# Causal masks of two heads by an index select on GpSimd, the last row in halves, and a new order, in an early-fusion kernel on eight cores

## The chip, the cores and the metric

One Trainium2 chip, all 8 NeuronCores. Each core computes 4 of the 32 rows of the batch, with no traffic between cores. The metric is the device time of one launch in microseconds, that of the slowest core. A core has five engines with instruction queues of their own: TensorE (PE), VectorE (DVE), ScalarE (ACT), GpSimd (POOL) and SyncE (SP, which issues DMAs); they meet only at semaphores.

## The reference, cut to what matters

```python
h = gelu(conv_patches(x) @ W + bias)               # 4 tokens of an image row
h = concat([h, txt], axis=1)                       # [32, 132, 64]
h = h + self_attention(layernorm(h), Wq, Wk, Wv)
h = h + ffn(layernorm(h), ...)

def ffn(x, ...):                                   # nh = ne = 4, d = 16, s = 132
    sx = einsum('bsh,ndh->bnsd', x, hl_w) + hl_b
    pad = sx == 0
    q = einsum('bnsd,neod->bneso', sx, wq)         # four queries (experts) a head
    k, v = einsum('bnsd,nod->bnso', sx, wk), einsum('bnsd,nod->bnso', sx, wv)
    causal = where(tril(ones((s, s))), 0, -inf)
    att = softmax(einsum('bnesd,bntd->bnest', q, k) * d ** 0.5 + causal)
    out = where(pad, 0, einsum('bnest,bntd->bnesd', att, v))
    gs = softmax(einsum('bnsf,nef->bnse', out, gate_w) + gate_b)
    hn = layernorm(einsum('bnsed,bnse->bnsd', out, gs) + sx[arange(nh), arange(nh)])
    fx = concat_heads(hn)
    hx = layernorm(where(fx == 0, 0, fc2(relu(where(fx == 0, 0, fc1(fx))))) + fx)
    return hx * softmax(hx @ fgate_w.T)            # a gate for each head
```

The residual `sx[arange(nh), arange(nh)]` comes from the first four rows of the batch, so every core runs the front part for 8 rows: its own four and the four shared ones.

## The kernel before

The program is written by hand, one block of code for each engine, with semaphore counts in place of barriers. In time it has four parts.

*Front.* Convolution of the image rows (two products a tap group, L1505), layer norm, 64-wide self-attention and the second layer norm, for text and image tokens; the eight rows are taken as two groups, 0 and 1, that share most of the code (`turn`, `scores`, `weigh` and their `tok_` forms). While data are on their way PE runs idle matmuls (`keep_warm`, L1495: 128x512 bf16 of a constant tile into a free bank). How many stand at each place is a number in the tables `WARM`, `FILL1`, `FILL2` and `C_WARM`.

*Projection.* `project(b)` (L1681) makes queries and keys of the expert attention of row b. ACT and DVE split them into three bf16 parts (`high`, `mid` on ACT, `take_rest`, `low` on DVE), and DMAs of SP and POOL stack the parts on partitions (`qstack`, `kstack`), so that one bf16 product of 96 rows gives float32 scores.

*Rows.* For each row b of four, with 4 heads n, keys on partitions and 512 columns (two halves h, 128 queries q, two experts o in a column pair):
- `pass1(b, k)` makes scores with queries on partitions (L1728, L1732), DVE's `row_max` (L1217) takes their maxima, `split_max` splits them into bf16 parts, PE's `turn_max` (L1767) turns them, ACT's `m_out` copies them (L844), and POOL's `send_maxima(b)` (L664) writes them by DMA as three more rows of `qstack`. For the last row four small products subtract the maxima (L1756) in place of that DMA.
- `pass2(b, n)` starts its bank with a mask product, identity times a table of 0 and a large negative number (L1752), and adds the scores with the maxima subtracted (L1758). ACT's `exp_main(b, n)` (L851) writes the exponential to `pT[b % 2]`, which holds four heads.
- `weigh_b(b)` (L1781) multiplies the four heads by the values, 16 + 1 columns each, into bank 4, each head behind its exponential; the extra column gives the sum. DVE's `mask_out(b)` (L1237) copies the bank to `u_sb`, zeroing padded queries; PE's `turn_out` (L1795) applies output and gate weights; ACT's `tile_out` (L865) copies that to `o_tiles`.
- The last four queries of each row go a way of their own (`tail_scores`, `tail_max`, `exp_tail`, `tail_probs`, `tail_turn`, `tail_weigh`, `mask_tail`), and `tail_residuals` and `residuals` make the residual of the shared rows.

*Token parts.* For the five tiles of 128 tokens, in four groups (0: tile 0, 1: tiles 1 and 2, 2: tile 3, 3: tile 4): gates, mix, layer norm, the two layers, layer norm, head gates, store. Each step of each group has a number in the table `C_PLAN`; its integer part is the `token_part(point)` call at which an engine emits it, and within one point steps run by the fraction. POOL computes the powers that the norms need (L607).

The order of everything else is that of the calls in `row0` to `row3` and `last_row`, of which each engine has its own version, and each engine runs its list strictly in order.

`exp_main(b, n)` of two following heads use banks 2 and 3 in turn, so `pass2(b, n)` waits for the exponential two heads before. `weigh_b(b)` waits for bank 4 to be copied out by `tile_out` of the row before.

Of the kernel before, what the change touches and what calls it, by code (L numbers as in the profile page):

```python
# [14 lines left out]
ALU = mybir.AluOpType  # L15
# [5 lines left out]
B = BATCH // CORES  # L21
# [7 lines left out]
HP = 32  # L29
# [5 lines left out]
P = 128  # L35
# [41 lines left out]
POOL_QUERIES = {0: (3, 5)}  # L77
SENDS = 2 * PAIRS - len(POOL_KEYS)
POINTS = 4
C_BANKS = (5, 6, 0, 1)  # L80
C2_BANKS = (5, 3, 7, 5)
# [13 lines left out]
    "nonzero": (18.003, 21.059, 21.146, 26.817),
    "first": (18.066, 21.113, 24.153, 27.66),
    "hidden": (18.06, 21.086, 26.17, 26.939),
    "second": (20.68, 21.53, 26.933, 27.693),
    "masked": (20.927, 24.087, 26.227, 27.005),
    "center2": (24.117, 24.159, 26.966, 28.736),  # L100
    "square2": (24.126, 26.939, 26.975, 28.77),
    "var2": (24.213, 26.23, 26.883, 28.767),
    "deviation2": (26.82, 26.939, 26.945, 27.19),
    "head_gates": (26.2, 26.942, 27.63, 28.797),
    "affine": (26.88, 26.972, 27.187, 27.669),
    "hexp": (26.96, 28.706, 28.797, 28.803),
    "result": (26.883, 27.672, 28.773, 28.797),
    "send": (26.23, 26.912, 28.676, 28.8)}

C_WARM = {('turn1', 0): 4, ('first', 1): 3, ('second', 2): 9, ('turn1', 1): 2, ('center2', 3): 3}  # L110
# [89 lines left out]
def fusion_kernel(nc, x, txt, tokw, ca, c128, c64, fc, masks, out):  # L200
    ctx = ExitStack()
    with ctx:
# [239 lines left out]
        s_ex = sem("s_ex")  # L442
        s_qt = sem("s_qt")
# [138 lines left out]
        def _(pool):  # L582
# [82 lines left out]

            send_keys(0)
# [7 lines left out]
            send_maxima(0)  # L674
            send_maxima(1)
            rs_tok2(1)
            rs2(1)
            send_maxima(2)
            for point in range(LAST_POINT + 1):
                run_steps(point, {"deviation1": c_deviation1, "deviation2": c_deviation2, "affine": c_affine})  # L680

        @block.scalar
        def _(act):
# [1411 lines left out]
```

## Time and profile before

| | us |
|---|---|
| median of 3 runs | 103.61 |
| lowest and highest run | 103.08, 105.18 |
| the profiled execution | 104.48 |
| its span, slowest core (core 1) | 102.6 |
| span of cores 0 to 7 | 101.1, 102.6, 99.4, 101.6, 100.7, 96.3, 98.9, 98.3 |
| granted TensorE clock of cores 0 to 7 | 0.955, 0.872, 0.902, 0.954, 0.904, 0.936, 0.917, 0.931 |

| engine, core 1 | busy us | share of the span |
|---|---|---|
| PE | 87.9 | 86% |
| DVE | 64.1 | 62% |
| ACT | 39.4 | 38% |
| POOL | 34.0 | 33% |

All eight cores run the same program, and their spans differ by 6.3 us. The granted clock is a share of full speed, a mean over the span. Time is read stretch by stretch, cut at three instructions that every core has: the first projection product, the first product of `weigh_b(0)` and the first of `weigh_b(3)`. Busy time of PE contains the idle matmuls. A row of a timeline or a chain gives its start, its duration and, in brackets, the idle time ahead of it on its engine with what ended it.

### The profile page before, as it was taken

Reading aid. Unit: us, or ns where it says so; the run is one execution under the profiler, and the core shown is the slowest. Engines: PE = TensorE matmul, PEld = TensorE weight load, DVE = VectorE, ACT = ScalarE, POOL = GpSimd, SP = SyncE. Lnnn points to the kernel's source line nnn. Section 1 sums busy time; section 2 is a strip of 40 time slices with the busy share of each in tenths; the row PEclk is TensorE's granted clock in tenths of the full one; section 3 lists DMA queues with packets and bytes.
Section 4 is the critical chain, followed back from the end, with each engine's and each line's share of the span. In section 5 each row is a group of like instructions: output and inputs, shape, how many; then the busy total and the mean of one; then the engine's idle time right before and its main releaser. Section 6 shows DMA issues by size and latency. Waiting matters only on the chain.

```text
span 102.6 us, 1796 instructions; the slowest of 8 cores (96.3 to 102.6 us)
## 1 busy us (share of the span) xinstructions
PE 87.9 (86%) x601; PEld 49.8 (49%) x601; DVE 64.1 (62%) x232; ACT 39.4 (38%) x115; POOL 34.0 (33%) x68
## 2 busy tenths in 40 slices
PE   5987899998699997959895999999979799999600
PEld 2361565674366764727452467464254444734200
DVE  5834928658204634795994663967999993441862
ACT  0507244502435477122374367177462411120310
POOL 7204203003205779942035002000402333560960
PEclk9995559999957999985999999999999975557995
DMA  1866700000001575424231000000000000000010
GB/s 19 240 191 98 276 0 0 6 0 3 0 0 30 135 104 124 91 69 113 71 81 47 8 0 8 0 6 0 0 0 0 3 0 0 0 0 13 0 27 13
DMA packets 6810, 4.55 MB, mean 44 GB/s; under 512 B 2220, under 2 KB 6505, under 8 KB 6802
## 3 DMA queue, kind: packets, MB, share of 16 engines
q1 hardware_dynamic: 5554, 3.39, 14.2%
q10 hardware_dynamic: 576, 0.62, 2.1%
q0 software_dynamic: 672, 0.44, 1.9%
q8 instruction: 4, 0.07, 0.3%
q14 instruction: 4, 0.03, 0.1%
HBM read 2.11 MB, written 0.14 MB: 22 GB/s over the span
## 4 chain that ended last, share of the span: by engine, by line
PE 54%; DVE 18%; DMA 12%; issue 4%; SPq 3%; POOL 3%; ACT 3%; DVEq 0%; POOLq 0%
PE bank L1495 10%; DMA tokw_sb<-in_tokw 5%; DMA qstack<-parts 4%; DMA qstack<-mpartsT 3%; PE bank L1728 3%; PE bank L1781 3%; PE bank L1752 3%; PE bank L1795 2%; PE bank L1758 2%; PE bank L1857 2%; PE bank L1560 2%; POOL rs L607 2%; SPq L552 2%; PE bank L1732 2%; PE bank L1880 2%
## 5 line engine op out<-in xcount | busy, mean ns | idle before, releaser
L1495 PE MATMUL bank<-idle 128*128 128x512 bf16 x67 | 23.3, 482 | 1.2 <-DVE idle L990 1.2
L607 POOL TENSOR_TENSOR rs<-var,half_neg 128x4 f32<-128x4 f32 (+1 forms) x8 | 9.4, 1170 | 24.3 <-DVE var L1318 18.7
L1495 PEld LDWEIGHTS bank<-idle 128*128 128x128 bf16 x67 | 6.7, 114 | 9.3 <-issue 5.2
L851 ACT ACTIVATE pT<-bank 128x512 f32<-128x512 f32 x16 | 9.2, 588 | 4.9 <-PE bank L1758 4.6
L639 POOL DMA_DIRECT2D kstack<-parts x16 | 8.4, 530 | 5.3 <-ACT parts L808 5.3
L607 POOL TENSOR_TENSOR rstd<-var,half_neg 128x4 f32<-128x4 f32 x4 | 4.1, 1016 | 16.2 <-DVE var L1013 9.8
L1217 DVE TENSOR_REDUCE mx<-bank 128x4 f32<-128x512 f32 (+1 forms) x12 | 7.9, 681 | 1.8 <-PE bank L1732 1.7
L1752 PE MATMUL bank<-masks_sb 128*128 128x512 bf16 x16 | 6.1, 383 | 1.0 <-DMA qstack<-mpartsT 1.0
L1205 DVE TENSOR_TENSOR rest<-bank,parts 128x396 f32<-128x396 f32 x4 | 2.3, 567 | 6.9 <-ACT parts L808 6.9
L664 POOL DMA_DIRECT2D qstack<-mpartsT x3 | 1.8, 614 | 13.8 <-ACT mpartsT L844 13.8
L1758 PE MATMUL bank<-qstack,kstack 99*128 99x512 bf16 (+1 forms) x16 | 6.1, 383 | 0.0
L1728 PE MATMUL bank<-kstack,qstack 96*128 96x64 bf16 (+1 forms) x64 | 5.2, 219 | 0.5 <-DMA qstack<-parts 0.5
L1728 PEld LDWEIGHTS bank<-kstack,qstack 96*128 96x128 bf16 x64 | 3.9, 106 | 3.0 <-issue 1.2
L1781 PE MATMUL bank<-pT,va 128*32 128x512 f32 x32 | 4.3, 603 | 0.7 <-issue 0.7
L1795 PEld LDWEIGHTS bank<-k,u_sb 128*128 128x128 f32 x32 | 4.3, 197 | 0.4 <-issue 0.2
L1795 PE MATMUL bank<-k,u_sb 128*128 128x84 f32 x32 | 4.4, 279 | 0.0
L1732 PE MATMUL bank<-masks_sb 128*128 128x256 bf16 (+1 forms) x12 | 4.1, 341 | 0.0
L1237 DVE TENSOR_TENSOR u_sb<-bank,nz 128x512 f32<-128x512 f32 x4 | 2.7, 687 | 1.8 <-PE bank L1781 1.8
L1210 DVE TENSOR_TENSOR parts<-rest,parts 128x396 bf16<-128x396 f32 x4 | 2.3, 572 | 2.4 <-ACT parts L813 2.4
L813 ACT ACTIVATE parts<-rest 128x396 bf16<-128x396 f32 x4 | 2.1, 533 | 3.3 <-DVE rest L1205 3.3
L881 ACT ACTIVATE fxT<-bank,k 64x128 f32<-64x128 f32 (+1 forms) x4 | 1.9, 477 | 3.8 <-PE bank L1839 3.8
L1350 DVE TENSOR_REDUCE var<-ysq 128x4 f32<-128x68 f32 (+1 forms) x4 | 0.9, 235 | 3.8 <-ACT ysq L887 3.8
(248 smaller groups left out, 190.2 us busy)
## 6 DMA issues: line engine op xcount, KB each, us to landing
qstack<-parts SPq DMA_DIRECT2D x22, 66.0 KB, 2.8
k<-in_c SPq DMA_DIRECT2D x1, 522.5 KB
masks_f<-in_masks SPq DMA_DIRECT2D x1, 264.0 KB, 4.5
kstack<-parts POOLq DMA_DIRECT2D x16, 16.5 KB, 3.5
text<-in_txt ACTq DMA_DIRECT2D x2, 128.0 KB, 5.4
tokw_sb<-in_tokw ACTq DMA_DIRECT2D x1, 224.0 KB, 3.8
tokw_sb<-in_tokw SPq DMA_DIRECT2D x1, 192.0 KB, 5.2
kA<-in_ca SPq DMA_DIRECT2D x1, 136.0 KB, 5.7
```

The lines of the kernel that those rows point to most:

```text
L607: return pool.tensor_tensor(rs, var, half_neg[0:rows, 0:n], ALU.pow)
L639: pool.dma_start(kstack[b][in_stack(i)], parts[b][0:P:2, part, QH:PCOLS]).then_inc(keys_in[b], 16)
L851: act.activation(pT[b % 2][:, n, :], banks[2 + n % 2][:, :], ACT.Exp).then_inc(s_ex, 1)
L1217: dve.tensor_reduce(dst, banks[k % 2][:, :].rearrange("p (a t) -> p a t", t=keys), axis=AX, op=ALU.max).then_inc(s_p1_free, 1)
L1237: dve.tensor_tensor(u_sb[b % 2][:].rearrange("p (h t o) -> p h t o", h=NE // 2, o=2), banks[4][:, :].rearrange("p (h t o) -> p h t o", h=N ...
L1495: pe.matmul(bank[:, :], idle[:, 0:P], idle[:], start=True, stop=True)
L1728: pe.matmul(bank[:, i * keys:(i + 1) * keys], qstack[b][0:ROWS, n, cols], kstack[b][0:ROWS, n, 0:keys], start=(i == 0), stop=False)
L1732: pe.matmul(late, ident_bf, mask, start=False, stop=True).then_inc(s_p1, 1)
L1752: pe.matmul(bank[:, :], ident_bf, mask_cols, start=True, stop=False)
L1758: pe.matmul(bank[:, :].rearrange("p (h q) -> p h q", h=NE // 2), kstack[b][0:rows, n, 0:MAIN], by_half(b, n, rows), start=False, stop=True ...
L1781: mm = pe.matmul(banks[4][HP * n:HP * (n + 1), :], va[:, b, n, :], pT[b % 2][:, n, :], start=True, stop=True)
L1795: mm = pe.matmul(bank[0:rows, e * OC:(e + 1) * OC], src, c("wo")[:, e * OC:(e + 1) * OC], start=True, stop=True)
```

## The change

1. *Masks.* A new table `POOL_MASKED = (2, 2, 2, 2)` says for how many heads of each row the mask product is left out: heads 0 and 1, 8 of 16 products. In their place POOL runs `mask(b, n)`, an affine select in place over `pT` (128x512 f32) behind the exponential, which writes 0 where the key comes after the query. `weigh_b` waits for these heads on POOL's semaphore `s_pm`, for the others on the exponential.
2. *Last row.* `weigh_b(3)` is done in two halves of 256 columns, eight products into two banks, each half with a semaphore step of its own; `mask_out(3)` copies half by half, and `turn_out(3)` waits for the second half only at its third product. `weigh_b(3)` now waits for all exponentials and masks ahead of its first product.
3. *Order and idle matmuls.* The calls in the rows of PE, ACT, DVE and POOL, and the numbers of `C_PLAN`, are rearranged, and the idle matmuls are 90 in place of 67: ahead of the inputs 18 (9), text norm 5 (3), second text norm 0 (5), probabilities 4 (0), token norm 1 (0), attended 10 (5), token probabilities 0 (1), second norm 3 (0), parts 7 (3), row 0 maxima 5 (0), shared token probabilities 1 (2), tail 2 (3); `FILL1` 12 (7) and `FILL2` 3 (0); `C_WARM` 11 (21).

The core of the diff (the rest are more calls moved in the same way, and the numbers of `C_PLAN`):

```diff
+POOL_MASKED = (2, 2, 2, 2)
+LAST_BANKS = (4, 1)
-C_WARM = {('turn1', 0): 4, ('first', 1): 3, ('second', 2): 9, ('turn1', 1): 2, ('center2', 3): 3}
+C_WARM = {('turn1', 0): 2, ('turn1', 1): 9}
-FILL1 = {(0, 1): 6, (2, 0): 1}
-FILL2 = {}
+FILL1 = {(2, 0): 9, (0, 1): 2, (1, 2): 1}
+FILL2 = {(3, 1): 2, (2, 3): 1}
-WARM = {'text_norm': 3, 'text_norm2': 5, 'inputs': 9, ...
+WARM = {'text_norm': 5, 'text_norm2': 0, 'inputs': 18, ...
...
+            def mask(b, n):
+                pool.wait_ge(s_ex, b * NH + n + 1)
+                p = pT[b % 2][:, n, :].rearrange("p (h q o) -> p h q o", h=NE // 2, o=2)
+                pool.affine_select(p, p, [[0, NE // 2], [1, MAIN], [0, 2]], ALU.is_ge, 0.0, base=0, channel_multiplier=-1).then_inc(s_pm, 1)
...
             send_maxima(0)
+            mask(0, 0)
             send_maxima(1)
+            mask(0, 1)
+            rs2(1)
             rs_tok2(1)
-            rs2(1)
+            mask(1, 0)
+            mask(1, 1)
             send_maxima(2)
+            mask(2, 0)
...
@@ def row1(), ACT
+                tail_probs(0)
                 tail_queries(1)
-                tail_probs(0)
                 exp_main(0, 0)
+                exp_main(0, 1)
+                exp_main(0, 2)
                 m_out(1)
-                exp_main(0, 1)
+                exp_tail(1)
+                square2(1)
                 tok_square2(1)
-                square2(1)
-                exp_main(0, 2)
-                exp_tail(1)
                 exp_main(0, 3)
@@ def row2(), ACT
                 exp_main(1, 2)
+                exp_main(1, 3)
                 tile_out(0)
                 tail_queries(3)
-                exp_main(1, 3)
@@ def mask_out(b), DVE
+                if b == B - 1:
+                    for h in range(2):
+                        dve.wait_ge(s_av, B + h)
+                        dve.tensor_tensor(u_sb[b % 2][:, h * HALF:(h + 1) * HALF]..., ALU.mult).then_inc(s_uc, 1)
+                    return
@@ def row2(), DVE
                 row_max(2, 0)
+                row_max(2, 1)
                 norm2(1)
+                mask_tail(1)
+                tok_norm2(1)
                 mask_out(0)
-                tok_norm2(1)
-                mask_tail(1)
-                row_max(2, 1)
-                row_max(2, 2)
                 tail_max(2)
                 tail_residuals()
+                row_max(2, 2)
                 split_max(2)
@@ def row3(), DVE
                 row_max(3, 0)
-                row_max(3, 1)
                 tail_max(3)
                 mask_out(1)
+                row_max(3, 1)
+                residuals()
                 row_max(3, 2)
                 split_max(3)
-                residuals()
@@ def pass2(b, n), PE
-                pe.matmul(bank[:, :], ident_bf, mask_cols, start=True, stop=False)
+                on_pe = n >= POOL_MASKED[b]
+                if on_pe:
+                    pe.matmul(bank[:, :], ident_bf, mask_cols, start=True, stop=False)
@@ def weigh_b(b), PE
+                if b == B - 1:
+                    pe.wait_ge(s_mev, B)
+                    pe.wait_ge(s_ex, NH * B)
+                    pe.wait_ge(s_pm, sum(POOL_MASKED))
+                    for h in range(2):
+                        cols = slice(h * HALF, (h + 1) * HALF)
+                        for n in range(NH):
+                            mm = pe.matmul(banks[LAST_BANKS[h]][HP * n:HP * (n + 1), cols], va[:, b, n, :], pT[b % 2][:, n, cols], start=True, stop=True)
+                        mm.then_inc(s_av, 1)
+                    return
                 for n in range(NH):
-                    pe.wait_ge(s_ex, NH * b + n + 1)
+                    if n < POOL_MASKED[b]:
+                        pe.wait_ge(s_pm, sum(POOL_MASKED[0:b]) + n + 1)
+                    else:
+                        pe.wait_ge(s_ex, NH * b + n + 1)
@@ def row1(), PE
+                pass2(0, 2)
                 turn_max(1)
-                pass2(0, 2)
+                pass2(0, 3)
                 keep_warm(WARM["tail"], banks[4])
-                pass2(0, 3)
@@ def row2(), PE
                 tail_turn(1)
-                pass2(1, 0)
                 weigh_b(0)
                 tail_weigh(1)
+                pass2(1, 0)
                 pass1(2, 2)
```

Three places show what the lists of the engines make of it. First POOL from the padding test `nz` on, before: the DMAs of the maxima (`qstack`) and the powers of the norms.

```order
L673 TENSOR_SCALAR nz<-sxT 128x528
L664 DMA qstack0<-mpartsT0 3x8x256
L664 DMA qstack1<-mpartsT1 3x8x256
L607 TENSOR_TENSOR k_rs2<-k_var2,half_neg 16x1
L607 TENSOR_TENSOR rstd2<-var2,half_neg 128x4
L664 DMA qstack2<-mpartsT2 3x8x256
L607 TENSOR_TENSOR rs_10<-var_10,half_neg 128x4
```

And now, with the selects on `pT0` and `pT1`, the exponentials of even and odd rows.

```order
L682 TENSOR_SCALAR nz<-sxT 128x528
L667 DMA qstack0<-mpartsT0 3x8x256
L673 AFFINE_SELECT pT0<-pT0 128x512
L667 DMA qstack1<-mpartsT1 3x8x256
L673 AFFINE_SELECT pT0<-pT0 128x512
L610 TENSOR_TENSOR rstd2<-var2,half_neg 128x4
L610 TENSOR_TENSOR k_rs2<-k_var2,half_neg 16x1
L673 AFFINE_SELECT pT1<-pT1 128x512 x2
L667 DMA qstack2<-mpartsT2 3x8x256
L673 AFFINE_SELECT pT0<-pT0 128x512 x2
L673 AFFINE_SELECT pT1<-pT1 128x512 x2
L610 TENSOR_TENSOR rs_10<-var_10,half_neg 128x4
```

The DMA of row 1's maxima stands behind one select, that of row 2's behind four, and the first power of the token parts (`rs_10`) behind all eight.

Second DVE in row 2, from the copy of row 0's weighed heads (`u_sb0`) to the split of row 2's maxima (`mx2`, `mparts2`), before.

```order
L1237 TENSOR_TENSOR u_sb0<-bank4,nz 128x512
L1142 TENSOR_TENSOR k_xn2r<-k_xc2,k_rs2 16x128
L1246 TENSOR_TENSOR u_tail<-bank7,nz 128x2x4x2
L1217 TENSOR_REDUCE mx2<-bank1 128x4
L1217 TENSOR_REDUCE mx2<-bank0 128x4
L1256 TENSOR_TENSOR st_m<-bank7,k128 128x132
L1258 TENSOR_REDUCE nmt<-st_m 128x1
L1462 COPY sx_rep<-xr 128x32
L1223 CAST mparts2<-mx2 128x16
```

And now.

```order
L1234 TENSOR_REDUCE mx2<-bank1 128x4
L1067 TENSOR_TENSOR xn2<-xc2,rstd2 128x256
L1270 TENSOR_TENSOR u_tail<-bank7,nz 128x2x4x2
L1159 TENSOR_TENSOR k_xn2r<-k_xc2,k_rs2 16x128
L1261 TENSOR_TENSOR u_sb0<-bank4,nz 128x512
L1280 TENSOR_TENSOR st_m<-bank7,k128 128x132
L1282 TENSOR_REDUCE nmt<-st_m 128x1
L1486 COPY sx_rep<-xr 128x32
L1234 TENSOR_REDUCE mx2<-bank0 128x4
L1240 CAST mparts2<-mx2 128x16
```

The last row maximum of row 2 (`bank0`) has moved behind the tail's maximum (`st_m`, `nmt`) and behind the copy `sx_rep` of `tail_residuals`, which waits for ACT's `xr`.

Third PE in the tail, from group 2's first layer (`first`, bank0 from `fxT`) to group 3's, before.

```order
L1848 MATMUL bank0<-fxT,fc_sb 64x128
L1870 MATMUL bank7<-w2,fxT 128x80
L1880 MATMUL bank3<-w2,zT1 128x80 x2
L1839 MATMUL bank1<-kA,yn3 64x128
L1857 MATMUL bank0<-hT,fc_sb 64x128
L1495 MATMUL bank2<-idle 128x512 x9
L1880 MATMUL bank7<-w2,zT2 128x80
L1848 MATMUL bank1<-fxT,fc_sb 64x128
```

And now.

```order
L1889 MATMUL bank0<-fxT,fc_sb 64x128
L1911 MATMUL bank7<-w2,fxT 128x80
L1921 MATMUL bank3<-w2,zT1 128x80 x2
L1898 MATMUL bank0<-hT,fc_sb 64x128
L1880 MATMUL bank1<-kA,yn3 64x128
L1921 MATMUL bank7<-w2,zT2 128x80
L1889 MATMUL bank1<-fxT,fc_sb 64x128
```

The nine idle matmuls between the second layer of group 2 (`hT`) and the product that reads its result (`zT2`) are gone, and the turn of `yn3` stands in their place.

## Rows read from the trace of the kernel before

**Rows 1.** Stretches of core 3: us, busy PE/PEld/DVE/ACT/POOL (instructions), clock, DMA share, GB/s
```profile
0.00:32.36 32.36, 28.65 (x140) 16.77 (x140) 16.89 (x57) 10.66 (x29) 7.14 (x27) 1.00 0.26 66
32.36:57.76 25.40, 22.48 (x189) 14.46 (x189) 16.18 (x45) 11.52 (x34) 14.40 (x24) 0.93 0.42 87
57.76:77.99 20.23, 19.54 (x197) 11.05 (x197) 14.94 (x53) 11.64 (x33) 1.66 (x2) 1.00 0.01 3
77.99:101.60 23.61, 16.54 (x78) 7.99 (x78) 15.71 (x79) 5.54 (x19) 10.83 (x15) 0.87 0.03 6
```

**Rows 2.** Stretches of core 5 (full clock in the second): same columns
```profile
29.90:53.99 24.09, 21.15 (x189) 13.32 (x189) 15.92 (x45) 11.53 (x34) 14.40 (x24) 1.00 0.48 90
...
74.23:96.30 22.07, 14.93 (x78) 7.55 (x78) 15.71 (x79) 5.54 (x19) 10.84 (x15) 0.88 0.03 7
```

**Rows 3.** Stretches of core 1 (the slowest): same columns
```profile
0.00:29.36 29.36, 25.37 (x140) 14.24 (x140) 16.91 (x57) 10.70 (x29) 7.14 (x27) 0.87 0.27 73
...
76.57:102.60 26.03, 19.32 (x78) 9.40 (x78) 15.83 (x79) 5.44 (x19) 10.85 (x15) 0.76 0.03 6
```

**Rows 4.** Page part 5, idle matmuls: busy us, mean ns | idle before
```profile
L1495 PE MATMUL bank<-idle 128*128 128x512 bf16 x67 | 23.3, 482 | 1.2 <-DVE idle L990 1.2
```

**Rows 5.** Chain of waits, core 1: start us, us, what
```profile
6.46 0.90 PE bank L1505 x12
...
10.52 0.69 PE bank L1516 x2
...
19.88 0.63 PE bank L1557 x2
...
58.24 0.22 PE bank L1752
...
77.72 0.69 DVE u_sb L1237
```

**Rows 6.** Timeline, core 1, first idle matmuls: start us, us, engine, line
```profile
1.18 3.83 PE L1495 MATMUL bank<-idle 128*128 128x512 bf16 x9 [1.18 <-DVE idle L990]
```

**Rows 7.** Timeline, core 3, two products of the start
```profile
11.51 0.69 PE L1516 MATMUL bank<-kA,xn 128*128 128x128 f32 x2 [1.05 <-DVE xn L1017]
...
22.81 0.70 PE L1557 MATMUL bank<-vt_blk,probsT 16*128 16x260 f32 x2
```

**Rows 8.** Timeline, core 5, row 0 exponentials, maxima and product
```profile
49.07 0.60 ACT L851 ACTIVATE pT<-bank 128x512 f32<-128x512 f32 x1 [1.45 <-PE bank L1758]
...
50.75 0.58 POOL L664 DMA_DIRECT2D qstack<-mpartsT  x1 [4.12 <-ACT mpartsT L844]
...
52.54 0.57 ACT L851 ACTIVATE pT<-bank 128x512 f32<-128x512 f32 x1
...
53.46 0.38 PE L1752 MATMUL bank<-masks_sb 128*128 128x512 bf16 x1 [0.34 <-DMA qstack<-mpartsT]
```

**Rows 9.** POOL by line and shape, core 1: two nearest operations
```profile
L673 POOL TENSOR_SCALAR nz<-sxT 128x528 f32<-128x528 f32 x1 | 2.0, 2016 | 0.0
...
L596 POOL MEMSET va<- 128x512 f32 x1 | 0.6, 557 | 0.0
```

**Rows 10.** Timeline, core 5, DVE and ACT in row 2
```profile
57.72 0.17 DVE L1462 COPY sx_rep<-xr 128x32 f32<-128x32 f32 x1
57.80 0.17 DVE L1223 CAST mparts<-mx 128x16 bf16<-128x16 f32 x1
...
60.22 0.44 ACT L865 ACTIVATE o_tiles<-bank 128x336 f32<-128x336 f32 x1
...
60.70 0.25 DVE L1279 RECIPROCAL rden<-o_tiles 128x16 f32<-128x16 f32 x1 [2.10 <-ACT o_tiles L865]
```

**Rows 11.** Timeline, core 5, tail: idle matmuls, next operand, next product
```profile
85.47 2.12 PE L1495 MATMUL bank<-idle 128*128 128x512 bf16 x9
...
85.90 0.27 DVE L1344 TENSOR_TENSOR zT<-bank,fx_nz 64x128 f32<-64x128 f32 x1
...
87.52 0.45 PE L1880 MATMUL bank<-w,zT 64*128 64x80 f32 x2
```

More of the change, by code:

```diff
@@ L95 @@
[L95 to L105, printed above, removed]
@@ L106 @@
[L106 to L110 removed]
+    "gates": (11.979, 15.994, 17.41, 18.063),
+    "gexp": (13.964, 16.0, 17.47, 20.954),
+    "mix": (15.988, 17.41, 18.027, 20.96),
+    "square1": (15.973, 19.04, 20.924, 21.083),
+    "var1": (15.991, 17.443, 20.924, 21.143),
+    "deviation1": (16.03, 20.963, 20.987, 26.26),
@@ new lines @@
+    "norm1": (17.44, 18.063, 21.083, 26.194),
+    "turn1": (17.473, 20.894, 24.111, 26.939),
+    "fxT": (18.057, 20.954, 21.113, 26.877),
+    "nonzero": (19.103, 18.106, 24.096, 26.817),
+    "first": (18.06, 21.083, 26.877, 27.693),
+    "hidden": (18.06, 21.14, 26.194, 26.88),
+    "second": (18.103, 26.227, 26.933, 27.726),
+    "masked": (18.106, 26.164, 26.224, 27.005),
+    "center2": (26.197, 26.909, 27.124, 28.827),
+    "square2": (26.17, 26.82, 27.154, 28.773),
+    "var2": (24.141, 26.23, 26.936, 28.739),
@@ L111 @@
+    "deviation2": (26.877, 26.883, 26.945, 27.63),
+    "head_gates": (26.2, 26.975, 27.157, 28.797),
+    "affine": (26.88, 26.972, 27.6, 27.669),
+    "hexp": (26.879, 27.69, 28.742, 28.803),
+    "result": (26.969, 27.6, 28.773, 28.797),
+    "send": (26.203, 26.79, 26.942, 27.621)}
+C_WARM = {('turn1', 0): 2, ('turn1', 1): 9}
 GT = max(b - a for a, b in C_TILES)
 CGROUPS = len(C_TILES)
-FILL1 = {(0, 1): 6, (2, 0): 1}
-FILL2 = {}
-WARM = {'text_norm': 3, 'text_norm2': 5, 'inputs': 9, 'text_keys': 2, 'token_norm': 0, 'token_queries': 2, 'probs': 0, 'ones': 2, 'token_probs': 1, 'attended': 5, 'norm2': 0, 'heads': 2, 'parts': 3, 'shared_token_probs': 2, 'tail': 3, 'maxima': 0}
+FILL1 = {(2, 0): 9, (0, 1): 2, (1, 2): 1}
@@ L119 @@
+FILL2 = {(3, 1): 2, (2, 3): 1}
+WARM = {'text_norm': 5, 'text_norm2': 0, 'inputs': 18, 'text_keys': 2, 'token_norm': 1, 'token_queries': 2, 'probs': 4, 'ones': 2, 'token_probs': 0, 'attended': 10, 'norm2': 3, 'heads': 2, 'parts': 7, 'shared_token_probs': 1, 'tail': 2, 'maxima': 5}
 CA = {}
@@ L1793, in turn_out @@
                 for e in range(NE):
+                    if not tails and b == B - 1 and e == NE // 2:
+                        pe.wait_ge(s_uc, B + 1)
                     src = u_tail[:, e].rearrange("p b t -> p (b t)") if tails else u_sb[b % 2][:, (e // 2) * HALF + e % 2:(e // 2 + 1) * HALF:2]
@@ L1940, in row3 @@
             def row3():
-                token_part(12)
                 pass1(3, 0)
                 pass1(3, 1)
+                weigh_b(1)
                 tail_scores(3)
-                weigh_b(1)
-                pass1(3, 2)
                 pass2(2, 0)
                 pass2(2, 1)
+                pass1(3, 2)
                 tail_turn(3)
+                token_part(12)
                 turn_out(1)
+                tail_weigh(3)
                 pass2(2, 2)
+                turn_max(3)
+                pass2(2, 3)
                 token_part(14)
-                tail_weigh(3)
-                turn_max(3)
+                token_part(13)
+                turn_out(TAIL_TILE)
                 token_part(15)
-                token_part(13)
-                pass2(2, 3)
-                turn_out(TAIL_TILE)
             def last_row():
```

104 lines of the change are left out of this document (51 added, 53 removed).

## The prediction

> **What bounds the kernel now.** The spans of the cores were read first: the profiled execution took 104.48 us, of which the slowest core's span is 102.6 (core 1, the end of its windows [rows 3]), so 1.88 us lie outside any span. Core 3 ends at 101.6 [rows 1], and 101.6 + 1.88 = 103.5 is the median of the runs shown (103.61); core 1's extra is in its tail. So the sum is made on cores like 3, and its result is compared with both times: 104.48 of this execution, 103.61 of the runs.
>
> Then each core was cut at the same three instructions: the first `project`, the first `weigh_b`, the last `weigh_b` [rows 1 to 3]. The reader sees four stretches with different limits. In the start core 3 takes 32.36 us and core 1 29.36. From projection to weighing, core 5, at granted clock 1.00, takes 24.09, core 3 25.40. From `weigh_b(0)` to `weigh_b(3)` core 3 takes 20.23 us with PE busy 19.54 (the others differ by 0.04): that stretch is TensorE's. In the tail PE works 14.93 of 22.07 us in core 5 and DVE 15.71, nobody is full, and the clock decides between 22.07 and core 1's 26.03 at 0.76.
>
> Last, the lines: 67 idle matmuls hold PE for 23.3 us [rows 4], more than any other line. A mask product costs 0.22 us of PE when the next product follows it (`L1752` in the chain of core 1 [rows 5]), and there are 16.
>
> **The change, stretch by stretch.**
>
> *Start: nine more idle matmuls.* The first nine take 3.83 us [rows 6], 0.426 each, 512 columns at 1.2 GHz. Eighteen end at 1.18 + 18 x 0.426 = 8.85. On core 1 the convolution ran from 6.46 to 7.36 [rows 5], so it ends at some 9.8, up to 2.4 later; the token path of DVE behind it waits as long. This can be paid back: from the first `turn` to `tok_weigh`'s first matmuls core 3 takes 22.81 - 11.51 = 11.3 us [rows 7], where `turn` and `tok_weigh` last as long at its end as at its start, and core 1 19.88 - 10.52 = 9.4 [rows 5]. A core that is at 2.4 GHz from here on gains at least 1.9 against core 3, and more if none of it ran slow. The other idle moves (attended +5, norm2 +3, probs +4, text_norm2 -5) lie in waits for DVE. Bounds: -1.9 to +2.4. I take -0.9 against core 3: 31.5.
>
> *Projection to weigh_b(0).* Twelve more idle matmuls, at 0.22 each 2.6 us. Five stand ahead of `turn_max(0)`, where PE waits for DVE's split; the others ahead of the parts' landing and the last exponential, also waits. Cost taken: 0. Without that cover it would be 2.6. ACT now runs `exp_tail(1)` and two squares ahead of exp(0,3), which on core 5 ran at 52.54 [rows 8]; with three activations of at most an exponential's 0.57 it comes 1.2 later and `weigh_b(0)`, at 53.99 [rows 2], some 0.45 later. Two masks fewer give 0.4, of which nothing is counted, since they lay beside waits (one stood 0.34 for a DMA [rows 8]); core 5, at full clock, stands for this stretch: 24.09 + 0.45 = 24.5. Core 3's 25.4 is the other end.
>
> *The masks on GpSimd.* No row of before shows an affine select. The nearest on the same engine are the memset of 128x512 f32, 0.557 us, and the comparison `nz` over 128x528, 2.016 us [rows 9]; `nz` reads, compares and writes as the select does, so I take its price scaled to 512 columns, 1.96, called 2.0. Range 0.56 to 2.0; above it nothing in the rows sets an end, which rival D keeps. By core 5's times [rows 8]: exp(0,0) runs 49.07 to 49.67, mask(0,0) to 51.7; then `send_maxima(1)`, which stood at 50.75, starts 1.0 later and takes 0.58; mask(0,1) runs 52.3 to 54.3, 0.15 ahead of the new `weigh_b(0)` at 54.45. `pass2(1,0)`, which reads those maxima, now stands behind `weigh_b(0)` and `tail_weigh(1)`, and covers the 1.0. So hidden, but with a decision point near 2.1 us a mask: each tenth beyond costs two tenths. In the other rows POOL has only the variances' powers besides (1.66 us busy in 20 [rows 1]).
>
> By the Trainium skill (GPSIMD Engine Reference, Elementwise — side-by-side cycle accounting) a one-input pass runs at about 1.03 cycles an element, an estimate of 0.44 us for 512, while data-dependent branching costs about 12 an element, an estimate of 5.1 us. `nz`'s 2.016 us lies between, so by the trace neither rate is this engine's for a comparison; with the first the sum stays as it is, with the second rival D comes about.
>
> *weigh_b(0) to weigh_b(3).* PE: six masks away, 6 x 0.22 = -1.3; three idle matmuls more, +0.65: 19.6 if PE alone sets it. But DVE gets later. `row_max(2,2)` now stands behind `tail_residuals`, whose first copy ran at 57.72 on core 5 because it needs ACT's and PE's turned row, against a split that began at 57.80 [rows 10]: the row maximum, a pass of about 0.7 (the like pass over 128x512 for `u_sb` took 0.69 [rows 5]), then follows the copy's end at 57.89, and the split of row 2 begins some 0.8 later. `tile_out(0)`, at 60.22, is moved behind an exponential of 0.57, and the gates that wait for it (60.70) begin about 1.4 later with the 0.8 ahead of them. Row 3's maxima, with `residuals` and `mask_out(1)` now ahead of them, I put 2.0 later. PE has 1.3 of slack there (what the masks gave), so 20.23 + 0.7 = 20.9.
>
> *Tail.* Nine idle matmuls before `second(2)` go: on core 5 they ran 85.47 to 87.59, and the product behind them started at 87.52, though its operand zT was there at 85.90 + 0.27 = 86.17 [rows 11]: -1.35. The last row in halves lets `turn_out(3)` start when half of `mask_out(3)` is done: half of `u_sb`'s 0.69 [rows 5], -0.35. The lag of DVE that the stretch ahead did not show, 2.0 - 0.7 = +1.3. Seven more idles at `turn1(1)` and eight fewer at three other places lie beside DVE's mixes: 0. From core 5's 22.07 that is 21.7. Fewer idle matmuls leave the clock of the tail no higher than before, so core 3's whole excess over core 5, 23.61 - 22.07 = 1.54, stays: 23.2.
>
> Sum: 31.5 + 24.5 + 20.9 + 23.2 + 1.88 = **102.0 us**, 2.4% under this execution and 1.5% under the median.
>
> **The rivals.**
>
> *A, the forecast* (0.45): PE gains the masks and the tail's idles, DVE gives most of the middle back. Its own range is 100.9 to 103.4, from 0.7 less lag to a start that pays back nothing of the 0.9 and a little more. Of the 0.45, 0.12 lies under 101.5.
>
> *B, PE sets everything* (0.25). The middle is 97% PE-busy today [rows 1]; if the new order takes DVE's work in time, the stretch is 20.23 - 1.3 + 0.65 - 0.4 of gaps = 19.2, and the tail begins without lag and with most of core 5's clock: 23.2 - 1.3 - 1.2 = 20.7. With core 3's 25.4 ahead: 31.5 + 25.4 + 19.2 + 20.7 + 1.9 = 98.7. For it speaks PE's share; against it, that `tile_out(0)` and the split were waited for even before.
>
> *C, the start's delay stays* (0.18). If the clock falls again after the convolution, as on core 1 (0.87 over the start [rows 3]), the delay is not given back: 32.4 + 2.0 in place of 31.5, so 102.0 + 2.9 = 104.9, and 105.6 with the whole 2.4 and a little of the clock's loss. It decides once less than 0.9 of the delay comes back. Some 0.07 of it is slower than before by 2%, the rest within.
>
> *D, the masks come late* (0.12). At 3.0 us each, `weigh_b(0)` waits 1.9 longer and row 1, whose two masks follow two powers on POOL, 1.5 with PE standing still; part of the first is paid by work put behind it, so 102.0 + 3.4 + 0.5 of lag carried on = 105.9. It decides at 2.1 us. Against it stands `nz` alone. A first select that must fetch its code would come to the same.
>
> The Trainium skill (GPSIMD Engine Reference, Instruction dispatch) puts the first call of a freshly loaded kernel at some 6 us more; no run here shows it for a select.
>
> **How the numbers follow.** Faster by over 2% is under 101.5: 0.12 of A and 0.25 of B, 0.37. Slower by over 2% is over 105.7: 0.07 of C and 0.11 of D, 0.18. Within (2% is about what can be told from no change here): the rest, 0.45. The range goes from B's 98.5 to C's end at 105.6; beyond lie about 0.11 of D and 0.09 under B.
>
> **What would show it.** Start: the second `weigh` pair at 2.4 GHz durations, and the stretch at 31 to 32. Masks: eight POOL rows of 0.6 to 2.0 us, and `weigh_b` released by ACT rather than POOL; released by POOL at row 0 or 1 means D. Middle: 20.9 with PE waiting for DVE's split of row 3 (A), or 19.2 without (B). Tail: the product of zT2 right behind its operand, clock as before. Wrong altogether would be a select far over 2.1 us, or a tail whose clock falls below 0.76 for want of idle matmuls.

## The result, and the profile after

The changed kernel takes 117.56 us (116.57 to 118.03, four runs) against 104.27 for the kernel before (103.08 to 105.18): a ratio of 1.136, interval 1.121 to 1.151. It is slower by 13 us, where 102.0 was forecast, and lies far outside the range.

The page's first part and the row of the select:

```profile
PE 91.4 (80%) x624; PEld 51.9 (45%) x624; DVE 76.9 (67%) x233; ACT 40.3 (35%) x115; POOL 52.6 (46%) x76
L673 POOL TENSOR_SCALAR_AFFINE_SELECT pT<-pT 128x512 f32<-128x512 f32 x8 | 18.4, 2314 | 16.5 <-ACT pT L868 16.5
```

A select takes 2.31 us, 0.3 more than the price from `nz` [rows 9]. The surprise is DVE: nearly the same instructions (233 for 232) are busy for 76.9 us, where they were 64.1. Something makes DVE's operations themselves longer.

In some executions the cores of one die, or a few cores, ran at a lower granted clock than the rest: this profile is one of them (cores 4 to 7), and of e3, e4 and e5 only one run each is free of it (118.34, 113.99 and 99.60 us). Core 1, cut at the same three instructions as in [rows 3]:

```profile
0.00:29.71 29.71, 26.03 (x157) 14.78 (x158) 16.91 (x57) 10.79 (x29) 6.99 (x27) 1.00 0.28 72
29.71:56.51 26.80, 22.79 (x197) 14.16 (x195) 18.24 (x41) 11.01 (x33) 17.52 (x24) 1.00 0.52 83
56.51:89.01 32.50, 25.65 (x197) 13.26 (x196) 24.21 (x55) 12.78 (x36) 16.99 (x10) 0.79 0.00 1
89.01:111.40 22.39, 14.31 (x76) 8.57 (x76) 16.11 (x81) 5.77 (x19) 10.87 (x15) 0.74 0.03 7
```

The loss is mostly in one place: `weigh_b(0)` to `weigh_b(3)` takes 32.50 us where core 3 took 20.23 before [rows 1]. DVE is busy for 24.21 of it instead of 14.94, and the clock is 0.79 instead of 1.00. What that looks like in the timeline of POOL, DVE and PE, while POOL masks row 1 and DVE splits the maxima of row 2:

```profile
59.38 4.59 POOL L673 TENSOR_SCALAR_AFFINE_SELECT pT<-pT 128x512 f32<-128x512 f32 x2 [0.60 <-ACT pT L868]
59.62 0.27 DVE L1280 TENSOR_TENSOR st_m<-bank,k 128x132 f32<-128x132 f32 x1
59.93 0.29 DVE L1282 TENSOR_REDUCE nmt<-st_m 128x1 f32<-128x132 f32 x1
60.19 1.54 DVE L1486 COPY sx_rep<-xr 128x32 f32<-128x32 f32 x1
61.38 0.68 DVE L1234 TENSOR_REDUCE mx<-bank 128x4 f32<-128x512 f32 x1
62.09 1.90 DVE L1240 CAST mparts<-mx 128x16 bf16<-128x16 f32 x1
64.03 0.17 DVE L1242 TENSOR_TENSOR mrest<-mx,mparts 128x16 f32<-128x16 f32 x1
64.67 0.28 PE L1793 MATMUL bank<-masks_sb,mparts 128*24 128x128 bf16 x2 [3.12 <-DVE mparts L1246]
```

Two selects run from 59.38 to 63.97, the first ending near 61.7. The copy `sx_rep` began at 60.19 and ended at 61.73: 1.54 us for what took 0.17 [rows 10]. The first cast of the split then ran until 63.99, the end of the second select: 1.90 us in place of 0.17. The reductions beside them (`nmt`, `mx`) and the sum `st_m`, one of whose inputs lies in PSUM, lasted what they always last. PE stood for 3.12 us. So a running select holds some operations of DVE until it is done, and lets others pass.

The masks themselves are not late. On all eight cores the selects of a row end before the first product of its `weigh_b`, by 1.2 us or more in rows 0 to 2 and by 0.2 or more in row 3; on core 1 they end at 54.74, 63.97, 77.99 and 87.48, and `weigh_b` starts at 56.51, 69.70, 83.43 and 89.01.

The mean stretches of the eight cores, worked out from the first instruction of each stretch in every core of one profiled execution (start; projection to `weigh_b(0)`; to `weigh_b(3)`; tail; their sum is the mean span):

| | start | to weigh_b(0) | to weigh_b(3) | tail | span |
|---|---|---|---|---|---|
| before | 30.8 | 25.3 | 20.2 | 23.5 | 99.9 |
| after | 30.2 | 27.1 | 32.4 | 23.4 | 113.1 |
| e1, masks on PE | 30.6 | 24.3 | 21.8 | 21.6 | 98.2 |
| e5, two heads unmasked | 30.5 | 24.4 | 20.6 | 21.2 | 96.7 |
| e9, memsets, casts as reductions | 30.4 | 24.3 | 21.2 | 21.1 | 96.9 |
| e10, masks on PE, nine idles at the inputs | 29.6 | 24.3 | 21.8 | 21.1 | 96.8 |

### The profile page after: what moved, and what is told of

It is laid out like the page before. It is cut to its first block, busy times and chain, and to the rows that moved or that the text cites. A ratio compares the mean times of both kernels' runs of the same rounds, so it can differ in the third digit from the quotient of the medians.

```text
span 114.8 us, 1854 instructions; the slowest of 8 cores (111.0 to 114.8 us)
## 1 busy us (share of the span) xinstructions
PE 91.4 (80%) x624; PEld 51.9 (45%) x624; DVE 76.9 (67%) x233; ACT 40.3 (35%) x115; POOL 52.6 (46%) x76
## 4 chain that ended last, share of the span: by engine, by line
PE 56%; DVE 28%; POOL 6%; issue 5%; ACT 2%; DVEq 0%; POOLq 0%
PE bank L1519 18%; DVE mparts L1240 3%; DVE mparts L1244 3%; PE bank L1820 2%; DVE mx L1234 2%; PE bank L1752 2%; PE bank L1836 2%; DVE mrest L1242 2%; POOL kstack L642 2%; PE bank L1584 2%; POOL rstd L610 2%; PE bank L1889 2%; DVE g L1327 2%; PE bank L1784 2%; PE bank L1921 2%
## 5 line engine op out<-in xcount | busy, mean ns | idle before, releaser
L1519 PE MATMUL bank<-idle 128*128 128x512 bf16 x90 | 27.5, 444 | 1.3 <-DVE idle L1007 1.3
L673 POOL TENSOR_SCALAR_AFFINE_SELECT pT<-pT 128x512 f32<-128x512 f32 x8 | 18.4, 2314 | 16.5 <-ACT pT L868 16.5
L1519 PEld LDWEIGHTS bank<-idle 128*128 128x128 bf16 x90 | 9.4, 112 | 12.8 <-issue 6.3
L1784 PE MATMUL bank<-qstack,kstack 99*128 99x512 bf16 (+1 forms) x16 | 6.9, 444 | 0.1
L837 ACT ACTIVATE pt_row<-st_m,nmt 128x132 f32<-128x132 f32 x4 | 1.6, 405 | 9.8 <-DVE nmt L1282 9.8
L1793 PE MATMUL bank<-masks_sb,mparts 128*24 128x128 bf16 x6 | 0.8, 223 | 5.2 <-DVE mparts L1246 5.2
L861 ACT ACTIVATE mpartsT<-bank 24x256 bf16<-24x256 f32 (+1 forms) x4 | 1.4, 347 | 9.6 <-PE bank L1793 7.3
L1778 PE MATMUL bank<-masks_sb 128*128 128x512 bf16 x8 | 3.5, 443 | 0.7 <-ACT pT L868 0.7
```

The source lines that it names most:

```text
L673: pool.affine_select(p, p, [[0, NE // 2], [1, MAIN], [0, 2]], ALU.is_ge, 0.0, base=0, channel_multiplier=-1).then_inc(s_pm, 1)
L1519: pe.matmul(bank[:, :], idle[:, 0:P], idle[:], start=True, stop=True)
L1778: pe.matmul(bank[:, :], ident_bf, mask_cols, start=True, stop=False)
L1784: pe.matmul(bank[:, :].rearrange("p (h q) -> p h q", h=NE // 2), kstack[b][0:rows, n, 0:MAIN], by_half(b, n, rows), start=(b < FOLDED and ...
```

## The experiments

Theory H: while a select runs on GpSimd, certain DVE operations are held to about its end; the chain of the maxima runs through DVE, so the time goes there. Rival L: the selects only come late for `weigh_b`. Rival O: the new order and its idle matmuls cost the time.

**e1: masks back on TensorE, everything else as changed.**

```diff
-POOL_MASKED = (2, 2, 2, 2)
+POOL_MASKED = (0, 0, 0, 0)
```

> The changed kernel with one thing undone: all sixteen mask products are back on TensorE and GpSimd runs no select; order, idle matmuls and the last row in halves stay as changed. Theory H (a select holds those DVE operations that start while it runs, until it ends): DVE's busy time falls from 75 to 77 us back to about 64, weigh_b(0) to weigh_b(3) takes 20 to 21.5 us in place of 32.5, and the time is 99 to 104. Rival O (the new order and its idle matmuls cost the time): 112 or more. Rival L (the selects only come late for weigh_b, 2.31 us against the 2.1 at which they were to decide): as H here.

101.31 us, 0.978 of before (0.965 to 0.991). DVE's busy time is back:

```profile
PE 84.9 (85%) x632; PEld 48.8 (49%) x632; DVE 64.0 (64%) x233; ACT 40.2 (40%) x115; POOL 33.9 (34%) x68
```

Rival O falls: the order alone costs nothing and gains some 2% (interval 0.9 to 3.5%). The selects cost 117.56 - 101.31 = 16 us, eight times 2.0.

**e2: the selects alone, in the old order.** `mask`, its calls on POOL and the waits of `weigh_b` put into the kernel before; order, idle matmuls and last row untouched.

> The kernel before with the selects alone: heads 0 and 1 of each row masked on GpSimd, weigh_b waits for them; order, idle matmuls and the whole last row as before. Theory H: the middle is lengthened by about the same as in the change, 112 to 119 us, DVE busy 73 or more. Rival O: 103 to 106. Rival L: 108 to 115 with DVE busy 64.

122.68 us, 1.186 of before (1.158 to 1.214), DVE busy 73.3: the loss belongs to the selects in either order. It is 3.7 us over the end of the range that H gave.

**e3: selects that nobody waits for.** Masks on TensorE; each select reads one spare tile and writes another.

```diff
-                pool.affine_select(p, p, ...
+                pool.affine_select(spare[:, 2 * b + n], spare_in, ...
```

> The order of the change, masks on TensorE, and the eight selects still run behind the same exponentials, but from a spare tile to a spare tile: nobody waits for them or reads them. Theory H: DVE operations are held as in the change, so DVE busy stays at 73 to 77 us and the time is 108 to 117. Rival L: no one waits for a select, so the time is that of the run with the masks on TensorE and no select, within 1.5 us, DVE busy 64.

118.91 us (118.34 to 119.03), DVE busy 77.0. The whole loss is there with no one waiting for a select; the expected 117 was passed by 1 to 2 us. Core 1:

```profile
61.69 4.59 POOL L678 TENSOR_SCALAR_AFFINE_SELECT spare<-spare_in 128x512 f32<-128x512 f32 x2 [0.88 <-ACT pT L873]
62.65 1.40 DVE L1491 COPY sx_rep<-xr 128x32 f32<-128x32 f32 x1 [0.40 <-ACT xr L757]
64.41 1.90 DVE L1245 CAST mparts<-mx 128x16 bf16<-128x16 f32 x1
```

Rival L, as lateness for `weigh_b`, falls by this run. The selects still stand ahead of the DMAs of the maxima in POOL's list; e9 answers that.

**e4: memsets in place of the selects.** Each select becomes a memset of a spare tile, which `weigh_b` waits for in the same way; eight heads stay unmasked.

```diff
-                pool.affine_select(p, p, ...).then_inc(s_pm, 1)
+                pool.memset(spare[:], 0.0).then_inc(s_pm, 1)        # 128x2560
```

> The changed kernel with each select replaced by a memset of a spare tile of 2560 columns, about as long (2.2 us), which weigh_b waits for as for the select; these eight heads are left unmasked. A memset reads nothing from SBUF. Theory H with the read side of the port as what is held: tensor operations with two SBUF inputs run at 0.17 us again, copies and casts may still be held, DVE busy 64 to 70 and the time 103 to 110. Rival L: the same wait for the same semaphore, so 115 to 118.

115.24 us (113.99 to 117.32), DVE busy 71.7. The operations came out by kind as H had them; DVE's busy time, 1.7 us over its range, and the time did not. Core 1, the same place as above:

```profile
56.57 4.59 POOL L677 MEMSET spare<- 128x2560 f32 x2 [0.84 <-ACT pT L872]
57.38 1.47 DVE L1490 COPY sx_rep<-xr 128x32 f32<-128x32 f32 x1 [0.20 <-ACT xr L756]
58.90 2.28 DVE L1244 CAST mparts<-mx 128x16 bf16<-128x16 f32 x1
```

And the first cast and the first subtraction of all four rows, grouped (busy us, mean ns):

```profile
L1244 DVE CAST mparts<-mx 128x16 bf16<-128x16 f32 x4 | 4.0, 995 | 0.2
L1246 DVE TENSOR_TENSOR mrest<-mx,mparts 128x16 f32<-128x16 f32 x4 | 0.7, 175 | 0.1
```

A memset, which reads nothing, holds the copy and the casts. The subtractions, with two inputs in SBUF, run free at 175 ns; in the changed kernel the first of them took 1.97 us in the split of row 3 (core 1). But the held casts stand in the same chain, and that was enough for nearly the whole loss. Left alone, this run could also be read as rival L, since it waits as late; e9 decides.

**e9: the same memsets, with the casts and the copy as another operation.**

```diff
-                dve.tensor_copy(mparts[b][:, 0, :], mx[b][:])
+                dve.tensor_reduce(mparts[b][:, 0, :], mx[b][:].unsqueeze(2), axis=AX, op=ALU.max)
```

and the same for the second cast and for `sx_rep`.

> The run with memsets of 2.23 us in place of the selects (115.2 us; its eight heads unmasked), with three DVE lines written as another operation: the two casts of split_max and the copy sx_rep become a maximum over an axis of length one, the same values by a reduction. GpSimd's list, its times and the semaphore that weigh_b waits for stay. Theory H, told by operation (a memset holds only copies and casts, and a reduction is never held): the held lines fall back to 0.2 us, DVE busy from 71.7 to 64 to 66, and the time to 101 to 106. Rival L (what is late for weigh_b costs the time): 112 or more.

101.46 us (100.25 to 101.77). With as many us of GpSimd work at the same places, and the same wait of `weigh_b`, the whole loss is gone:

```profile
58.13 4.59 POOL L677 MEMSET spare<- 128x2560 f32 x2 [0.84 <-ACT pT L872]
58.95 0.19 DVE L1490 TENSOR_REDUCE sx_rep<-xr 128x32 f32<-128x32 f32 x1 [0.20 <-ACT xr L756]
59.77 0.17 DVE L1244 TENSOR_REDUCE mparts<-mx 128x16 bf16<-128x16 f32 x1
59.97 0.17 DVE L1246 TENSOR_TENSOR mrest<-mx,mparts 128x16 f32<-128x16 f32 x1
```

H is shown: e9 differs from e4 in nothing but the kind of three DVE operations. Lateness costs little. GpSimd's list is as long as in e4, DMAs of the maxima and powers behind the memsets, and the middle is 21.2 us beside 20.6 in e5, which has no GpSimd work there: some 0.5 us.

**e13: the same three operations as reductions, under the real selects.**

> The changed kernel with its selects, and the two casts and the copy sx_rep as reductions, as in the run with memsets that took 101.5 us. Theory H told by operation: a select reads SBUF, so it also holds DVE operations with two SBUF inputs; behind each cast of split_max stands such a subtraction, which is then held in its place. DVE busy stays at 73 to 77 us and the time at 114 to 118. If copies and casts alone are held by a select: 101 to 105.

115.78 us, 1.125 of before (1.110 to 1.140), DVE busy 74.7. The hold passes to the next operation that can be held, the last subtraction of the split:

```profile
61.70 4.59 POOL L673 TENSOR_SCALAR_AFFINE_SELECT pT<-pT 128x512 f32<-128x512 f32 x2 [1.77 <-ACT pT L868]
63.59 0.17 DVE L1240 TENSOR_REDUCE mparts<-mx 128x16 bf16<-128x16 f32 x1
63.79 0.17 DVE L1242 TENSOR_TENSOR mrest<-mx,mparts 128x16 f32<-128x16 f32 x1
64.00 0.17 DVE L1244 TENSOR_REDUCE mparts<-mrest 128x16 bf16<-128x16 f32 x1
64.20 1.85 DVE L1246 TENSOR_TENSOR mparts<-mrest,mparts 128x16 bf16<-128x16 f32 x1
```

A select reads and writes, and it holds both kinds. Taking one kind away gains 1.8 us between the medians, which the two intervals (1.121 to 1.151 and 1.110 to 1.140) do not tell from nothing. No run takes both kinds away under real selects; that the hold is their whole cost rests on e3, on the durations, and on e9 for the memsets.

**e6: the selects moved behind the next row's split.** In POOL's list `send_maxima(b + 1)` stands ahead of row b's selects, and row 2's wait for `m_out(3)`.

> The changed kernel with GpSimd's list rearranged and nothing else: the selects of row b stand behind the DMA of the maxima of row b + 1 (for row 2, whose next row has no such DMA, behind ScalarE's copy of its maxima), so that none runs while DVE splits maxima; they come later for weigh_b. Theory H (held DVE operations on the chain of the maxima make the loss): the splits are back at 0.17 us an operation, DVE busy 66 to 71, time 106 to 112. Rival L (lateness): at least as slow as the change, 117 to 121.

118.94 us (118.07 to 119.41), DVE busy 76.6: a miss for H as I had put it, since not one us was saved. The splits were free, but the selects now met the token parts. Core 3:

```profile
60.51 0.17 DVE L1241 CAST mparts<-mx 128x16 bf16<-128x16 f32 x1
62.99 4.60 POOL L673 TENSOR_SCALAR_AFFINE_SELECT pT<-pT 128x512 f32<-128x512 f32 x2
64.07 3.35 DVE L1306 TENSOR_TENSOR pl<-o_tiles,rden 128x64 f32<-128x64 f32 x1
73.47 6.84 POOL L673 TENSOR_SCALAR_AFFINE_SELECT pT<-pT 128x512 f32<-128x512 f32 x3 [5.88 <-ACT mpartsT L862]
73.59 2.40 DVE L1331 TENSOR_TENSOR om<-o_tiles,g 128x256 f32<-128x256 f32 x1
```

`pl`, 0.22 us in the changed kernel, is held through two selects (3.35 us). How much of this run is the hold and how much the later masks was not taken apart.

**e8: only the last row's two selects.** `POOL_MASKED = (0, 0, 0, 2)`.

> The order of the change, masks of rows 0 to 2 back on TensorE, the two selects of the last row kept on GpSimd. No split follows there, only gates of token tiles on DVE. Theory H with the chain of the maxima as the costly place: 101.5 to 104, that is 0 to 2.5 us over all masks on TensorE (101.3). If each select costs the same wherever it stands (2 us each of the 16): 105 to 106.

106.46 us, 1.026 of before (1.023 to 1.030): 5 us over e1 for two selects, against at most 2.5 expected. They hold the gates, and the first product of the tail that reads their result, the turn of `yn`, waits 1.83 us for DVE. Core 0:

```profile
71.85 2.45 POOL L675 TENSOR_SCALAR_AFFINE_SELECT pT<-pT 128x512 f32<-128x512 f32 x1 [9.72 <-ACT pT L870]
72.81 1.27 DVE L1315 TENSOR_TENSOR lg<-lg,gm 128x32 f32<-128x32 f32 x1
74.90 2.31 POOL L675 TENSOR_SCALAR_AFFINE_SELECT pT<-pT 128x512 f32<-128x512 f32 x1 [0.60 <-ACT pT L870]
75.07 1.92 DVE L1329 TENSOR_TENSOR g<-g,ginv 128x32 f32<-128x32 f32 x1
```

The same core's tail, in the stretches:

```profile
77.42:103.00 25.58, 16.71 (x76) 8.96 (x76) 17.25 (x83) 5.71 (x19) 11.88 (x16) 0.66 0.03 6
```

25.58 us at clock 0.66, where core 0 of e1 took 21.14 at 0.79. The two held operations lost 2.8 us (1.27 and 1.92 for 0.2 each); how the rest divides between the chain behind them and the lower clock was not taken apart.

**e7: ten idle matmuls ahead of `turn_max` in rows 1 to 3**, where PE waits for the held split.

> The changed kernel with ten idle matmuls ahead of the turning of the maxima in rows 1 to 3, where TensorE waits some 3 us for the held split. Question: how much of the loss is the clock that falls in these waits. If the fall is a part of it, the granted clock of rows 1 to 3 rises from 0.75 to 0.85 of the profile after to 0.95 or more, and the time falls by 1 to 3 us, to 114.5 to 116.5. If only the held operations count, 117 to 119.

115.32 us, 1.114 of before (1.108 to 1.119). Core 5, `weigh_b(0)` to `weigh_b(1)`, on to `weigh_b(2)`, and the tail:

```profile
57.84:68.83 10.99, 10.19 (x107) 5.91 (x107) 7.87 (x18) 4.83 (x15) 6.53 (x5) 1.00 0.02 3
68.83:79.86 11.03, 9.81 (x83) 4.96 (x82) 9.80 (x26) 4.88 (x13) 4.88 (x3) 1.00 0.00 0
84.97:110.70 25.73, 17.17 (x76) 9.45 (x76) 17.30 (x83) 5.72 (x19) 11.85 (x16) 0.65 0.03 6
```

The clock of the first two is 1.00 (core 1 after: 0.85 and 0.75), and the middle takes 27.1 us instead of 32.5. The tail loses most of it again: 25.7 at clock 0.65, where core 1 after took 22.4 at 0.74. So of the 16 us some 2.2 are gained back by filling the held split's waits, as the time stands.

**e5: heads 0 and 1 masked nowhere.**

> The order of the change with heads 0 and 1 of each row masked nowhere: no mask product and no select for them, weigh_b waits for the exponentials alone. It gives what the change would be worth if a select cost nothing. Eight products of 0.22 us on TensorE are gone against the run with all masks on TensorE (101.3 us). If TensorE sets the middle (rival B of the prediction): 99.3 to 100.0. If DVE gives them back (forecast A): 100.5 to 101.5.

101.26 us (99.60 to 101.46). In the profiled run, 99.60, the middle is 1.0 us shorter than in e1 (20.6 on every core, 21.6 on seven of eight), and the time 1.7. The other three runs took 101.25 to 101.46 and show none of it. So a select that cost nothing would have gained something between 0 and 1.7 us here; one run does not settle it. Forecast A's 100.5 to 101.5 and rival B's 99.3 to 100.0 both stay open.

**e10, e11, e12, e14: what the other parts are worth**, all with the masks on TensorE, e10 to e12 on one chip.

> The run with all masks on TensorE and the order of the change once more, on the chip of the two runs that differ from it by one table each, and as the candidate that beats both kernels: 100.5 to 102, 2 to 3% under the kernel before.

e12: 101.23 us, 0.976 of before (0.970 to 0.983).

> All masks on TensorE in the order of the change, and the idle matmuls ahead of the inputs 9 again in place of 18. By the prediction the start with 18 is 0.9 us shorter on slow-starting cores than before; if that comes from the 18, this run is slower than the one with 18 by 0 to 1 us and its cores start anywhere from 29.4 to 32.4 us (18: 29.9 to 31.5). If the 18 only delay the convolution, it is faster by 0.5 to 2 us.

e10 (`'inputs': 18` to 9): 99.84 us, 0.963 of before (0.958 to 0.968), 1.4 less than e12. The nine extra idle matmuls delay the convolution, which began at 5.14 on core 0 here and at 7.19 in e12, and the start is 1.1 us longer with them in the mean of the cores (30.7 for 29.6).

> All masks on TensorE in the order of the change, with the idle matmuls of the token parts as before: 9 ahead of the product of zT2, 3 at first, 3 at center2, 4 and 2 at the turns in place of 2 and 9. By the prediction the nine cost 1.35 us of the tail: the last weigh_b to the end takes 22.4 to 23 us in place of 21.1 to 21.5, and the time is 1 to 2 us over the run without them. If the tail's gain came from the halves or the order: the same time within 0.5.

e11 (`C_WARM` as before): 102.13 to 102.55 us in the three of its eight runs that the ratio of 0.987 (0.979 to 0.996) is taken from (median of all 104.42), 1.1% over e12 by the ratios. The tails of core 0, e11 and then e12:

```profile
76.81:99.20 22.39, 14.57 (x84) 8.10 (x86) 15.48 (x81) 5.55 (x19) 10.87 (x15) 0.92 0.03 7
```

```profile
77.27:98.30 21.03, 12.50 (x75) 7.49 (x76) 15.79 (x81) 5.62 (x19) 10.84 (x15) 0.82 0.04 8
```

1.36 us, at a lower clock without them. In e11 the product of `zT2` starts at 89.91, 1.8 us behind its operand (88.14); in e12 at 88.81, 0.1 behind it.

> The fastest run so far (masks on TensorE, nine idle matmuls ahead of the inputs, 99.8 us) with the last row whole again: four products of 512 columns, one mask_out, turn_out behind it. The prediction put the halves at 0.35 us: 100.0 to 100.4. If they bring nothing or cost by their eight products and the wait for all exponentials: 99.3 to 99.9.

e14 (e10 with `weigh_b(3)`, `mask_out(3)` and `turn_out(3)` whole): 99.70 us, 0.969 of before (0.961 to 0.976), on another chip than e10. The halves bring nothing that can be told. e10 and e14 are the versions that beat both kernels most clearly, by 3 to 4% of before and 15% of the change.

## Why the prediction was wrong, point by point

**The step that failed** is the one that ended "So hidden, but with a decision point near 2.1 us a mask". It looked for who waits for a select, found slack, and let DVE run beside POOL at its own price, so that what a select does to DVE stood at nothing in the sum, without a reason. The slack was there: no `weigh_b` waited for a select. What the runs show in place of the nothing: a select costs DVE the time that its held operations stand, wherever DVE is on the path. DVE's busy time grew by 76.9 - 64.0 = 12.9 us from e1 to the change, the time by 16.3, and the mean stretches by 2.8 (to `weigh_b(0)`), 10.6 (to `weigh_b(3)`) and 1.8 (tail). Not all of the 12.9 need lie on the path, and e7 shows that some 2.2 of the 16.3 hang on TensorE's clock; a full division was not made.

The trace before held the sign. The pass from which the select's price was taken, `nz`, holds a cast there. On core 1, the core of [rows 9]:

```profile
42.80 2.02 POOL L673 TENSOR_SCALAR nz<-sxT 128x528 f32<-128x528 f32 x1
44.32 0.54 DVE L1223 CAST mparts<-mx 128x16 bf16<-128x16 f32 x1
```

The cast took 0.54 us in place of 0.17 and ended with `nz` (44.86 beside 44.82). It is so on seven of the eight cores, with 0.28 to 0.54 us; on core 5, from which the prediction took its times, the cast began only 0.17 before the end of `nz` and took 0.20.

The Trainium skill (SBUF — State Buffer, Who interferes with whom) states this: DVE's second pair of SBUF ports is GpSimd's only one, and it is an exclusive lock; copies and casts in a two-port mode contend with any GpSimd instruction, operations with two SBUF inputs with one that reads, and reductions not at all. The trace agrees kind by kind for selects and memsets: e4 (cast held for 2.28 us by a memset, subtraction free), e9 (reduction free at 0.17), the change and e13 (subtraction held by a select, 1.85). Two rows do not fit, and stand in the last section: a subtraction that ran free under `nz`, which reads, and operations that ran free under a power. What the section states speaks against this change, and the prediction did not weigh it.

**Rival D** had the right sign and the wrong mechanism. It priced masks that come late at 105.9; the masks were not late, e9 puts lateness at some 0.5 us, and e3 shows that a select with no reader costs everything. The first select took 2.32 us on core 1, no longer than the others, so no fetch of code shows in it. The step inside it, the price of 2.0 us from `nz`, was 0.3 too low, and by e9 (2.23 us a memset, past the decision point of 2.1) that mattered little. (The range starts at 98.5, where rival B's own sum is 98.7; nothing hangs on it.)

**The start** (31.5 forecast; 29.95 on core 3, 30.2 in the mean) came out below, but for another reason than the one given. The delay by eighteen idles is not paid back in the mean: e10 starts 1.1 us sooner with nine (29.6 against 30.7 in e12). The clock did rise on three cores, with 0.75 to 0.78 between 10 and 20 us in e10 and 0.83 or 1.00 on the same cores in e12; on the others it was 0.92 to 1.00 with nine. That step failed too; rival C had the sign of it, but not the gain of the order that covered it.

**Projection to weigh_b(0)** (24.5): 24.3 without selects, so the sum of the idles in waits and the exponential's delay fits, without a run for either alone; 27.1 with selects.

**The middle** (20.9, rival B 19.2): 20.6 in e5 and 21.8 in e1, 32.4 in the change. The forecast of what is left without the hold was near. Its parts were not: with all masks on TensorE the new order costs 1.4 us here against before (21.6 for 20.2 on most cores), and the six products that fall into this stretch give 1.0 back, not 1.3.

**The tail** (23.2): the nine idles' 1.35 is near the 1.36 of e11, which puts back the whole table `C_WARM`. The halves' 0.35 is nothing (e14). The lag of 1.3 and the 1.54 of clock were too much: e1's tails are 21.05 to 21.3 us on six cores and 22.7 on two.

Without selects, the forecast of 102.0 stands beside 99.60 to 101.46 in e5, with errors of either sign in it; that it came so near is in part luck.

## What to carry to other kernels

Work moved to GpSimd is not beside DVE's work by being on another engine: list the DVE operations that will start while it runs, ask of each whether it copies, casts or reads two operands from SBUF, and charge what is left of the GpSimd instruction for it if it is on the chain. A memset in place of the GpSimd instruction, and a reduction over an axis of one in place of a cast, are two cheap runs that tell this hold apart from a late result. Look for the hold in the trace before, too: compare the durations of one operation across cores, inside and outside a GpSimd pass. And before pricing where a piece of work goes, take it away altogether (e5): here eight mask products were worth at most 1.7 us to begin with.

## What the runs showed of the hardware that was not expected

The hold does not always last to the instruction's end. A copy or cast ends with the select (61.73 beside some 61.7, 63.99 beside 63.97), while a held subtraction is over some 0.2 us ahead of it: in e13 it ended at 64.20 + 1.85 = 66.05, and the selects at 66.29. And `mrest` at 63.79 passed free in the last 0.2 us of the first one. Nor need the held operation start second: on core 1 of the change `xc`, with two SBUF inputs, began at 51.99, 0.42 ahead of a select, and ended with it at 54.75, 2.76 us for 0.42. And not every GpSimd instruction that reads holds operations with two SBUF inputs. Under `nz` on core 2 of before, which ran from 42.92 to 44.94, the two casts took 0.28 and 0.42 us, but the subtraction between them (44.34) its usual 0.17. A power over eight columns, 1.65 us on POOL, held nobody in the kernel before: on core 5 `fo_h`, with both inputs in SBUF, began inside it and took its usual 0.21.

```profile
86.45 1.65 POOL L607 TENSOR_TENSOR rs<-var,half_neg 128x8 f32<-128x8 f32 x1
86.72 0.21 DVE L1382 TENSOR_TENSOR fo_h<-fo_b,hg 128x64 f32<-128x64 f32 x1
```

What in a GpSimd instruction makes the hold is open: no run here varied its operation or its shape one at a time.
